# The value products of two key tiles issued in a row, with six half rows of exponentials buffered

### What is the reference?

```python
Q = _heads(x @ Wq.T + bq)            # 16 heads, 8 channels each, 2048 tokens
K = _heads(x @ Wk.T + bk)
V = _heads(x @ Wv.T + bv)
scores = einsum('bhqd,bhkd->bhqk', Q, K) * scale
scores = scores + c2p + p2c          # terms by clipped distance of query and key
probs = softmax(scores, axis=-1)
ctx = einsum('bhqk,bhkd->bhqd', probs, V)
return ctx @ Wo.T + bo
```

### Which lines change?

`prob` gets six slots in place of four. The value products of key tiles 2m and 2m+1 are both issued behind the scores of half 4m+5; before, each tile's were issued behind the second half of the tile after it. The products of the last two key tiles are issued at the head's end, as before. ScalarE's wait on the value products follows the number of slots. The matmuls, their shapes, their number and the order of the sum are the same.

```diff
+HALVES = 6
...
-        prob = sb("at_prob", [P, 4, 2 * BANK])
+        prob = sb("at_prob", [P, HALVES, 2 * BANK])
...
                     last = nc.tensor.matmul(ctx_ps[32 * g:32 * (g + 1), :], vh[:, pb, j, :],
-                                            prob[:, (2 * j + half) % 4, b * BANK:(b + 1) * BANK], start=(j == 0),
+                                            prob[:, (2 * j + half) % HALVES, b * BANK:(b + 1) * BANK], start=(j == 0),
                                             stop=(j == NT - 1), skip_group_check=True)
...
                         scores_b(hb, pb, n)
-                        if n % 2 and n > 1:
+                        if n % 4 == 1 and n > 1:
+                            values_b(hb, pb, n // 2 - 2)
                             values_b(hb, pb, n // 2 - 1)
                 if hb is not None:
+                    values_b(hb, pb, NT - 2)
                     values_b(hb, pb, NT - 1)
...
-                        if not (isinstance(hb, int) and hb == 0 and n < 4):
+                        if not (isinstance(hb, int) and hb == 0 and n < HALVES):
 
-                            act.wait_ge(pv, hb * NT + max(n // 2 - 1, 0))
-                        nc.scalar.activation(prob[:, n % 4, :], scores[:, n % 2, :, :].rearrange("p b q -> p (b q)"),
+                            act.wait_ge(pv, hb * NT + max((n - HALVES) // 2 + 1, 0))
+                        nc.scalar.activation(prob[:, n % HALVES, :], scores[:, n % 2, :, :].rearrange("p b q -> p (b q)"),
                                              ACT.Exp, scale=SCALE).then_inc(exped, 1)
```

### Where does the old version spend its time?

The page is one execution under the profiler, slowest core; times in us unless marked ns, Lnnn a source line. Parts: engine busy times, 40 slices in busy tenths (PEclk is TensorE's granted clock), DMA queues, the critical chain, the costliest instruction groups (busy, mean ns, idle before and its releaser), DMA issues. The chain is left out here.

```text
span 2066.1 us, 35072 instructions
## 1 busy us (share of the span) xinstructions
PE 1734.8 (84%) x12201; PEld 1002.7 (49%) x12201; DVE 1237.5 (60%) x2007; ACT 1077.6 (52%) x2004; POOL 552.6 (27%) x484
## 2 busy tenths in 40 slices
PE   5389999899899999989989999998356666579996
PEld 3255445454454444444444445442224554457885
DVE  6285655455455555565545556551569999847884
ACT  1125444454445544545445454455127787846996
POOL 3251313303133042231431314302213333201111
PEclk9599999999999999999999999998758777779998
DMA  6742413314133142241321413200158898905543
GB/s 163 204 98 50 101 32 83 70 39 101 32 83 72 42 102 45 63 96 37 83 60 49 94 38 83 55 1 3 38 217 335 352 378 344 358 37 192 194 175 135
DMA packets 48349, 244.44 MB, mean 118 GB/s; under 512 B 12210, under 2 KB 20530, under 8 KB 35650
## 3 DMA queue, kind: packets, MB, share of 16 engines
q1 hardware_dynamic: 38978, 103.39, 21.4%
q0 software_dynamic: 9216, 138.94, 17.3%
HBM read 228.73 MB, written 13.17 MB: 117 GB/s over the span
## 5 line engine op out<-in xcount | busy, mean ns | idle before, releaser
L822 DVE TENSOR_REDUCE at_mx<-at_ring 128x1 f32<-128x448 f32 (+1 forms) x990 | 564.5, 620 | 379.3 <-PE at_ring L678 379.3
L777 ACT ACTIVATE at_prob<-at_scores 128x1024 f32<-128x1024 f32 x512 | 520.5, 1024 | 363.5 <-PE at_scores L712 361.5
L584 POOL TENSOR_TENSOR at_diag<-at_diag,at_class 128x2048 f32<-128x2048 f32 x32 | 145.0, 4530 | 894.8 <-DMA at_diag<-qk_scratch 894.8
L748 PE MATMUL at_ctx<-at_prob,at_vh 128*32 128x512 f32 x2048 | 282.9, 625 | 2.0
L1226 ACT ACTIVATE le_q_prod<-le_q_rows,le_q_hid 128x128 f32<-128x128 f32 x768 | 228.4, 388 | 97.8 <-DVE le_q_hid L1199 96.4
L606 POOL TENSOR_SCALAR at_win<-at_win,at_mrow 128x256 f32<-128x256 f32 x256 | 231.3, 933 | 63.4 <-DVE at_mrow L826 63.4
L1290 PE MATMUL le_q_ps<-ident,le_q_prod 128*128 128x128 f32 x768 | 137.2, 354 | 115.1 <-ACT le_q_prod L1226 114.7
L819 DVE TENSOR_REDUCE at_mx<-at_win 128x8 f32<-128x512 f32 (+1 forms) x128 | 85.9, 671 | 208.9 <-ACT at_win L795 208.9
L647 PE MATMUL at_ring<-at_diag,at_tab 128*128 128x128 f32 x992 | 160.8, 311 | 53.0 <-DMA at_ra<-k_right_stack 30.9
L721 PE MATMUL at_scores<-ident,at_win 128*128 128x128 f32 x736 | 196.0, 317 | 5.5 <-issue 3.6
L1290 PEld LDWEIGHTS le_q_ps<-ident,le_q_prod 128*128 128x128 f32 x768 | 122.1, 185 | 131.6 <-ACT le_q_prod L1226 131.2
(11 more groups left out here) (228 smaller groups left out, 2235.2 us busy)
## 6 DMA issues: line engine op xcount, KB each, us to landing
at_diag<-qk_scratch SPq DMA_DIRECT2D x32, 1024.0 KB, 8.2
at_la<-k_left_stack SPq DMA_DIRECT2D x32, 240.0 KB
at_lb<-k_left_stack SPq DMA_DIRECT2D x32, 240.0 KB
at_qa<-q_stack SPq DMA_DIRECT2D x32, 228.0 KB
at_qb<-q_stack SPq DMA_DIRECT2D x32, 228.0 KB
at_ra<-k_left_stack SPq DMA_DIRECT2D x32, 192.0 KB
at_rb<-k_left_stack SPq DMA_DIRECT2D x32, 192.0 KB
at_tab<-ext_scratch SPq DMA_DIRECT2D x32, 184.0 KB, 3.2
```

The lines of the kernel that those rows point to most:

```text
L584: nc.gpsimd.tensor_tensor(v, v, class_mask[:, None, :].to_broadcast([P, T // CL, CL]), ALU.mult).then_inc(tables_ok[w], 1)
L748: last = nc.tensor.matmul(ctx_ps[32 * g:32 * (g + 1), :], vh[:, pb, j, :], prob[:, (2 * j + half) % 4, b * BANK:(b + 1) * BANK], start=(j ...
L777: nc.scalar.activation(prob[:, n % 4, :], scores[:, n % 2, :, :].rearrange("p b q -> p (b q)"), ACT.Exp, scale=SCALE).then_inc(exped, 1)
L822: nc.vector.reduce_max(mx[:, i, 4 + u:5 + u], bank(ha, pos)[:, 0:far_units(i)[u][0]], AX.X).then_inc(far_max, 1)
```

### How fast was the old version?

| what | value |
|---|---|
| time, median of 3 runs | 2075.36 us (2063.73 to 2079.54) |
| profiled execution, its own time | 2067.84 us |
| its span in the trace | 2066.1 us |
| TensorE matmuls busy over the span | 1734.8 us (84%) |
| VectorE / ScalarE / GpSimd busy | 1237.5 / 1077.6 / 552.6 us |
| attention, the stretch 60 to 1340 us: TensorE busy | 1166.91 us of 1280 |
| one heads' stretch, 600 to 1200 us: TensorE / VectorE / ScalarE busy | 563.07 / 321.85 / 293.69 us of 600 |
| granted TensorE clock, span / 600 to 1200 us | 0.907 / 0.97 |

### What was predicted before the run?

The prediction took TensorE as the bound where the change acts. About 13 us gained between paired tiles, less 8 us more waiting on VectorE, gave about -5 us: 2070 us, range 2045 to 2092 us.

### Faster or slower?

Change in run time: +0.59%.

The changed kernel took 2077.5 us (median of 17 runs, 2062.97 to 2089.81) against 2067.37 us for the kernel before (17 runs, 2048.58 to 2083.07): a ratio of 1.0059, 95% interval 1.0034 to 1.0084. It is slower by about 10 us, where 5 us faster was forecast: within 1%, but in the other direction. Ratios and intervals are estimated over fast runs alone, so they are not exactly the quotients of the medians printed beside them.

A forecast was written before the change was run, and what follows sets the result against it.

The forecast's parts named there:

- TensorE is the bound: Where the change acts, value products wait only 2.0 us; VectorE and ScalarE wait 379.3 and 361.5 us for TensorE.
- Each pair saves some 0.12 us: Where two tiles' value products meet on TensorE: 0.12 us saved per pair, 112 pairs, about 13 us.
- A burst lets VectorE empty the ring: Between value products, a 2 us burst lets VectorE empty three banks; TensorE's waits, about 23 us, grow by 8 us.
- the prediction's 600 us: Stretch with TensorE waits on VectorE of 6.4 and 4.5 us, taken as about 23 us over the attention.
- The sum, -5 us: Whole kernel: about 13 us gained on TensorE against 8 us more waiting on VectorE, about -5 us, 2070 us.
- The strongest way to the other side: Column groups save nothing between tiles, waits for VectorE double: +23 us, 2098 us; chance of slower by over 1%, 0.17.

### Why was the prediction wrong?

The main cause of the measured 10 us is the last head's part of the attention, which stands alone. 15 of the 16 heads make their scores and value products among the next head's banks of maxima (the mixed stretches); the last head has none beside it (the last stretch). With the value products of one key tile at a time the last stretch took 52.96 us, with those of two in a row (a pair) 63.26 us. With pairs in that stretch alone the whole kernel was slower by a ratio of 1.0048 (1.0006 to 1.0089), and with pairs everywhere but there it was not slower (0.9975, 0.9942 to 1.0008). With nothing between, ScalarE has little slack: an exponential takes 1.02 us, and two of them make up 2.04 of the 2.61 us of a key tile. A pair leaves ScalarE without scores for some 1.2 us, and then four halves of scores in a row must wait for their two buffers. TensorE idles 5.6 us more before the scores (4.4 us before, 10.0 after), and it is busy for 4.7 us more, 53.00 us in place of 48.31, for the same matmuls.

The longer busy time comes with a lower granted clock. In every trace the clock is at the half level for some part of the last stretch's first 24 us, and then comes back. From there it stayed up to the end in all three traces with one key tile at a time and ScalarE at its full work. In all three such traces with pairs it fell to the half level again, three or four times, each time within 1.4 us behind a wait of 0.5 to 1 us for an exponential, though not every such wait was followed by a fall. With pairs and exponentials of 256 columns no such wait was longer than 0.4 us, and the clock did not fall again. At full clock two key tiles took 5.86 us as a pair and 5.22 us singly. From the first pair of the last stretch to the seventh it took 42.0 us, and 32.0 us between the same two places before. Six steps of 0.64 us are about 4 of these 10 us; the other 6 came with the lower clock (an estimate from these rows). What the clock would have done with the same waits and no pairs was not run. The mean clock of a stretch can mislead here: with one key tile at a time put back it was 0.78, lower than the 0.81 with pairs, and yet the stretch took 55.03 us, as there the clock was at the half level from ahead of the stretch, partly while TensorE waited anyway, and then stayed up.

Step by step:

- **TensorE is the bound, so neither slots nor later value products free anything that ScalarE waited for.** This is the step that failed. It holds roughly, as an average of the mixed stretches, and not for the last one: the 361.5 us that ScalarE waits in the page sum two stages, and in the last stretch ScalarE's idle time was only 0.21 to 0.35 us an exponential. There the pairs made TensorE wait for ScalarE, 6.4 us in place of 0.8. The last head was never looked at apart, and the sum of the prediction has no term for its 10.3 us.
- **Each pair saves some 0.12 us, about 13 us in all.** Right in its mechanism and a little small: a pair takes 1.86 us against 2.00, 0.14 us. With maxima over 64 of 448 columns and exponentials over 256 of 1024 the pairs gained 0.20 us each in the mixed stretches, 20.5 us, although TensorE waited 4 us more for ScalarE's copies. So something more than the 0.14 us is won on the same side; that TensorE changes less often between full-width products and the four narrow ones is a likely reason, and no run isolates it.
- **A burst lets VectorE empty the ring, and TensorE's waits on it grow by a third, 8 us.** Wrong engine. TensorE's waits on VectorE's maxima hardly moved: in the whole attention they were 21.2 and 10.0 us at the two largest places before (31 us, where the prediction's 600 us gave it 23), and 22.0 and 7.9 after. What grew was ScalarE's share: the scores waited 10.2 us for exponentials in the mixed stretches, from nothing, and the banks 11.6 us for ScalarE's copies, from 8.0. With maxima over 64 columns and pairs the wait for exponentials was 15.9 us, and the mixed stretches were no shorter than with one key tile at a time (1183.99 and 1184.43 us); with short exponentials as well, the wait was gone and the gain came through. The value products that moved away had given ScalarE time to catch up.
- **The sum, -5 us**, was thus made of a gain too small, a harm put on the wrong engine, and nothing for the stretch that decided. The forecast of 2070 us lies only 7.5 us under the measured median, and that is partly luck: it was taken from a median of three runs, 2075.36 us, while 17 runs of the kernel before gave 2067.37. From that the same sum would give 2062, 15 us under.
- **The strongest way to the other side**, nothing saved between tiles and doubled waits for VectorE, did not occur: 0.14 us a pair was saved and those waits stayed. The kernel became slower by a way that the prediction did not name.

The Trainium skill, "PSUM — Partial Sum Buffer", section "Specifications (TRN2)", gives 8 banks per partition. The kernel's three of the ring, four of the scores and one of the context add up to that; no run here shows the limit or tried another split. If it holds, a third score buffer of two banks does not fit beside the rest. The six slots buffer what comes out of ScalarE, while in the traces the wait sits ahead of it, at the two score buffers.

### What carries over to other kernels?

When independent work is regrouped into longer bursts, ask of each other engine whether it has enough queued ahead of it to work through the burst, and whether there are buffers to take in the longer run that follows; the six slots behind ScalarE did not keep it from starving here. Judge it in each stage, and above all where the software pipeline drains, as there the filler work is absent: 4% of this attention outweighed the rest. A burst that makes the matmul engine wait may cost more than the wait: read the granted clock beside it, stretch by stretch. To find which engine eats a gain, make that engine's instructions short in both orders and compare the pair, not either one with the kernel before.

### What did the runs show that was not expected?

- Cutting VectorE's maxima from 448 to 64 columns (620 to 220 ns each), with one key tile at a time, took 90 us off the kernel, 80 of them in the mixed stretches. The trace of before puts only 30 us of TensorE's idle time there down to those maxima. Idle time in these stretches fell by 41 us, and TensorE's busy time by 39 us, from 1186.53 to 1147.16 us, for 8,935 and 8,934 instructions. Part of the 39 us is the clock, 0.96 and then 0.98: the clock stood at the half level for 89 us before and for 55 us then, so about 17 us, as an estimate. The other 22 us or so look like waiting that stood in the busy column. The Trainium skill, "Perfetto Trace Analysis", section "Tensor Engine Instruction (MATMUL, LD_WEIGHTS)", says that the end of a matmul in a profile is estimated and not observed. By that rule a wait that is shorter than the error of the estimated end need not show as idle time; these 22 us agree with it and do not prove it.
- Two narrow value products of successive key tiles meet with no gap that the profile shows: four passes take 1.86 us where two take 1.00. Leaving the first tile's products out of its place let the next unit start about 1.26 us sooner, not 1.00 (the same places of two heads set side by side). From these two figures a pair should save 1.26 - 0.86 = 0.40 us. With light maxima and light exponentials only 0.20 us a pair was measured, and the rest is not explained.
